# A sixteen-head attention loop on TensorE: one score in each step in place of two in each even step

**Profiler page.** The page is one execution under the profiler, slowest core; times in us unless marked ns, Lnnn a source line. Parts: engine busy times, 40 slices in busy tenths (PEclk is TensorE's granted clock), DMA queues, the critical chain, the costliest instruction groups (busy, mean ns, idle before and its releaser), DMA issues. The chain is left out here.

```text
span 3871.3 us, 64184 instructions
## 1 busy us (share of the span) xinstructions
PE 2797.9 (72%) x22261; PEld 1744.1 (45%) x22261; DVE 2614.4 (68%) x5832; ACT 1779.5 (46%) x3174; POOL 1620.8 (42%) x2248
## 2 busy tenths in 40 slices
PE   5869367776595668678588867687756788677946
PEld 4769212221595347557333335333334333354535
DVE  4645578886555863363388849688858788586768
ACT  2423246666321324344246653366643466645633
POOL 7655522220445223233356640256631466503743
PEclk9879679999697769879789989599978799897977
DMA  7123232220232012102122200122100222000000
GB/s 194 46 71 98 53 99 89 77 73 2 91 91 67 1 51 72 28 8 72 55 82 77 82 2 1 67 84 78 41 1 8 93 76 76 18 1 1 1 3 20
DMA packets 220978, 207.97 MB, mean 54 GB/s; under 512 B 49672, under 2 KB 197832, under 8 KB 219897
## 3 DMA queue, kind: packets, MB, share of 16 engines
q1 hardware_dynamic: 208376, 178.69, 14.3%
q0 software_dynamic: 12288, 25.19, 2.1%
HBM read 103.94 MB, written 97.91 MB: 52 GB/s over the span
## 5 line engine op out<-in xcount | busy, mean ns | idle before, releaser
L1036 DVE TENSOR_REDUCE l0b_negm<-l0b_ps_s 128x2 f32<-128x1024 f32 x256 | 304.2, 1220 | 55.4 <-PE l0b_ps_s L760 54.4
L850 ACT ACTIVATE l0b_E<-l0b_ps_t 128x1024 f32<-128x1024 f32 x242 | 247.8, 1024 | 124.2 <-PE l0b_ps_t L742 124.1
L1036 DVE TENSOR_REDUCE l2b_negm<-l2b_ps_s 128x2 f32<-128x256 f32 (+3 forms) x256 | 197.0, 819 | 30.9 <-PE l2b_ps_s L765 30.7
L850 ACT ACTIVATE l2a_E<-l2a_ps_t 128x768 f32<-128x768 f32 (+1 forms) x182 | 160.3, 881 | 118.2 <-PE l2a_ps_t L742 117.4
L850 ACT ACTIVATE l3a_E<-l3a_ps_t 128x768 f32<-128x768 f32 (+1 forms) x182 | 160.3, 881 | 117.1 <-PE l3a_ps_t L742 116.3
L1036 DVE TENSOR_REDUCE l3a_negm<-l3a_ps_s 128x2 f32<-128x256 f32 (+3 forms) x256 | 196.7, 818 | 17.2 <-PE l3a_ps_s L765 17.0
L1036 DVE TENSOR_REDUCE l2a_negm<-l2a_ps_s 128x2 f32<-128x256 f32 (+3 forms) x256 | 196.5, 817 | 15.6 <-PE l2a_ps_s L765 15.5
L850 ACT ACTIVATE l2b_E<-l2b_ps_t 128x768 f32<-128x768 f32 (+1 forms) x182 | 160.2, 880 | 99.2 <-PE l2b_ps_t L742 98.3
L937 POOL TENSOR_SCALAR_AFFINE_SELECT l2b_E<-l2b_E 128x256 f32<-128x256 f32 x256 | 99.8, 406 | 140.9 <-ACT l2b_E L850 140.0
L937 POOL TENSOR_SCALAR_AFFINE_SELECT l2a_E<-l2a_E 128x256 f32<-128x256 f32 x256 | 100.7, 407 | 135.8 <-ACT l2a_E L850 133.5
L937 POOL TENSOR_SCALAR_AFFINE_SELECT l3a_E<-l3a_E 128x256 f32<-128x256 f32 x256 | 100.7, 407 | 134.0 <-ACT l3a_E L850 131.7
(11 more groups left out here) (1016 smaller groups left out, 8545.8 us busy)
## 6 DMA issues: line engine op xcount, KB each, us to landing
room_up<-l0b_stack SPq DMA_DIRECT2D x32, 192.0 KB
room_down<-l0b_stack SPq DMA_DIRECT2D x32, 192.0 KB
room_up<-l2a_stack SPq DMA_DIRECT2D x32, 192.0 KB
room_down<-l2a_stack SPq DMA_DIRECT2D x32, 192.0 KB
room_up<-l2b_stack SPq DMA_DIRECT2D x32, 192.0 KB
room_down<-l2b_stack SPq DMA_DIRECT2D x32, 192.0 KB
room_up<-l3a_stack SPq DMA_DIRECT2D x32, 192.0 KB
room_down<-l3a_stack SPq DMA_DIRECT2D x32, 192.0 KB
```

Of the source, the lines that this page charges most:

```text
L850: act.activation(probs(n % 3, c, 0)[:, 2 * p:2 * p + 2, :], scores_room(T)[:, :, 0:width[c]], ACT.Exp, scale=scale).then_inc(probs_ready.s ...
L1036: e = dve.tensor_reduce(negm[:, qt, :, j], ps_s[n % 2][:, :, off:off + keys[qt]], AX.X, ALU.max, negate=True)
```

**Timings so far.**

- median of 3 runs: 3861.87 us
- profiled execution: 3873.07 us
- its span: 3871.3 us
- PE busy: 2797.9 us (72%)
- DVE busy: 2614.4 us (68%)
- ACT busy: 1779.5 us (46%)
- POOL busy: 1620.8 us (42%)
- plain scores of `l0b`, first to last start: 498.5 to 920.5 us
- plain scores of `l2a`: 1938.5 to 2260.8 us
- plain scores of `l2b`: 2471.6 to 2797.6 us
- plain scores of `l3a`: 3017.1 to 3338.4 us

**Task.**

```python
# l0b
scores = jnp.einsum('hbqd,hbkd->hbqk', Q, K)
atten = jax.nn.softmax(scores, axis=-1)
out = jnp.einsum('hbqk,hbkd->hbqd', atten, V).reshape(b, s, -1)
y = out + x                       # then normalised over tokens and channels
...
# l2a, l3a (with rotary q and k), l2b (without)
scores = jnp.einsum('bhqd,bhkd->bhqk', q, k) * scale
scores = jnp.where(causal, scores, -jnp.inf)
attn = softmax(scores)
ctx = jnp.einsum('bhqk,bhkd->bhqd', attn, v)
return ctx.transpose(0, 2, 1, 3).reshape(B, S, D) @ Wo + bo
```

**Change tried.** PE issues `scores(T + 3 * L)` in every step, odd ones too, behind the transposed score and ahead of the values. Before, both scores of a pair were issued in the even step. The order on the other engines, the buffers and all waits are as they were.

```diff
                 if 0 <= T < ALL:
                     scoresT(T, b, g, l)
-                if T % 2 == 0 and 0 <= T + 3 * L < ALL:
+                if 0 <= T + 3 * L < ALL:
                     scores(T + 3 * L)
-                    scores(T + 3 * L + 1)
                 if T % 2 == 1 and 0 <= T - 3 < ALL:
                     values((T - 3) // 2)
                 for what, n in spare_uses(b, g, l):
                     spare(what, n)
```

**Predicted.** The loop was taken as bound by one scoring buffer, the next transposed score waiting for the last exponential. Overruns of 12, 35 and 25 us less 29 relief and 25 credit gave +18 us: 3880 us, range 3825 to 3925.

**Effect.** Slower: a run takes 0.8% more time than it did.

The kernel with one score in each step takes 3892.66 us (median of 4 runs, 3891.62 to 3896.82), against 3863.97 us before (4 runs): 28.7 us slower by the medians. The ratio on record is 1.008, 95% interval 1.0067 to 1.0092, which is 26 to 36 us. The profiled execution took 3892.59 us.

The account below looks back on a forecast made before the run.

Parts of the forecast that it names:

- a score costs 0.21 us of PE: In each odd step, the moved score adds 0.21 us of PE time, estimated 0.25 us in causal stages with mask matmuls.
- plain odd steps overrun by 0.09 and 0.12 us: 128 first-stage odd steps overrun by 0.09 us, 12 us in all; 288 causal ones by 0.12 us, 35 us.
- odd steps with a spare product: Some 208 odd steps also carry a spare product, have no room, and cost 0.12 us more each, 25 us.
- about 128 even steps with a product are relieved: Even steps carrying a projection, value or maximum product lose a score and save 0.21 to 0.25 us each, 29 us.
- most of PE's waits for DVE's maxima go: Of about 59 us of PE's waits before scores in four stages, nearly all go; 25 us credited, many being hidden.
- The step that failed: The pair's second score asks for its buffer a step later; this was counted only as relieving PE's waits, 25 us credited.
- The sum: Over the four stages, overruns of 12, 35 and 25 us against relief of 29 and credit of 25: net +18 us.
- the term for the plain odd steps of the first stage: 128 odd steps of the first stage overrun by 0.09 us each, 12 us.
- the relief of the even steps: About 128 even steps with a product save 0.21 to 0.25 us each, 29 us.
- The rival: All waits for DVE are on the path, DVE runs without gaps: credit 59 us or more, about 3835 us; faster 0.30.

**Why the prediction was right, and what it left out.**

The measured outcome: with one score in each step the kernel is 28.7 us slower (3892.66 against 3863.97 us, ratio 1.008, 1.0067 to 1.0092). The main cause is that the moved score is work of PE in a step that was already full or nearly so. The steps of the loop alternate: in an odd step PE makes a transposed score, the value matmuls (1.07 us in the first stage) and often a transpose, all before the next transposed score may follow. A score put in there delays the next exponential by its own length: a full odd step went from 1.91 to 2.13 us in the first stage and from 1.86 to 2.08 us in a causal one. Where PE had room, it cost little (1.51 to 1.54 us). With both scores of a pair in the odd step the plain one grew further, to 1.75 us, and the kernel took 4055.26 us, though a lower clock and new waits for DVE are part of that sum. The even steps gave back less than the odd ones took: in the first stage 0.94 us for 1.57 us in a batch. A second cause sits in one step of the two stages with rotary q and k and is worth 9 to 12 of the 28.7 us. The clock is no cause: the four stages were granted 0.93, 0.94, 0.93 and 0.94 of it before and 0.95, 0.93, 0.94 and 0.95 after.

- **That the kernel would be slower, by 18 us, 3880 us with a range of 3825 to 3925.** It was slower by 28.7 us, at 3892.66 us, inside the range and forecast with a chance of 0.51 as the likeliest side. The forecast change was short by a third.
- **That a score costs 0.21 us of PE, 0.25 us in causal stages.** Right in the full odd steps: 0.21 to 0.22 us in both kinds of stage, and 0.28 us in some causal ones.
- **That plain odd steps overrun by 0.09 and 0.12 us.** Near in causal stages (0.09 to 0.12 us), too high in the first stage, which grew by 0.03 us. The room was read from the modelled end of the values, but the next matmul started before that end: 1.53 us from one transposed score to the next, with values that end, by the model, 0.07 us later.
- **That odd steps with a spare product (a transpose or a projection in the shared buffer) pay fully.** Right in most of them, 0.21 to 0.28 us. Some paid nothing or half: one step with a transpose back stayed at 1.85 us (in the causal stage without rotation), and one with the transpose of the maxima went from 1.46 to 1.58 us. Some without a product paid too: in the step before a group's sums are read ACT reads the sums ahead of its next exponential, so the later values delay it by 0.21 us (1.52 to 1.73 us).
- **That about 128 even steps with a product are relieved by 0.21 to 0.25 us each.** Right for the first projection of a batch (1.98 to 1.76 us and 1.93 to 1.65 us), and too much in sum: in the rotary stages the projection of k stayed at 1.97 us and that of the swapped k at 2.00 us in one of them (1.90 to 1.80 us in the other).
- **That most of PE's waits for DVE's maxima go, but only a part counts.** The waits fell from 15.6 to 5.3 us and from 14.4 to 4.6 us in the two stretches looked at, and the kernel still became slower. One of them, in an even step of the stage without rotation, was on the path: the step fell from 2.81 to 1.24 us. That stage did not gain or lose in sum (350.5 to 353.3 us before, 351.7 and 351.9 us after), as other steps of it grew.
- **The step that failed: that a later score costs DVE nothing.** The sum had the later score only as a relief for PE. In the rotary stages PE leaves the product of the swapped keys in a buffer that several products share, and DVE empties it behind the row maximum of a certain odd step. That step's score now comes one step later, DVE idles 0.85 us for it, and PE's next transpose waits 1.00 us for the buffer. The interval grew from 2.10 to 3.04 us, in ten places of the kernel. With the second score of that one pair issued early again, everything else as changed, PE waited 0.34 us, the interval was 2.10 us and the kernel took 3880.64 us, 12.0 us less (9.3 us by the distances from the kernel before).
- **The size of the sum.** Without that wait 16.7 to 19.4 us of loss remain, close to the 18 us of the sum. That is partly luck: the term for the plain odd steps of the first stage was three times too large, and the relief of the even steps was too large as well.
- **The rival, that PE's freed waits let the kernel reach 3835 us.** It did not happen: plain even steps kept their 1.24 and 1.51 us to the hundredth, and most odd steps grew.

By stages: with the two rotary stages alone changed the kernel was 17.9 us slower (13 to 26), with the first stage alone 2.4 us (1 to 9). The third causal stage was not changed by itself; five traces show no difference in it (351.8 us on average with pairs and with single scores). So about 8 of the 28.7 us have no place among the stages; they lie within the intervals of the three runs, and where they come from stays open.

**What to carry to other kernels.**

When two engines hand over in a fixed rhythm, do not even out the number of instructions in each step but the time: find the step that already fills the period and keep movable work out of it. Read the room of a step from the start of the next matmul and its wait, not from a modelled end. And for each instruction that is issued later, look at what the consumer has queued behind it: here a buffer was emptied behind a maximum that had to wait for it, and one pair in each of ten batches made 9 to 12 of 28.7 us.

**What the runs showed of the hardware beyond that.**

With TensorE's value matmuls made shorter (bf16 in place of fp32, 0.41 us for 1.07 us) and nothing else changed, the kernel took 135 us more (3995.18 against 3860.53 us): the granted clock of the whole execution was 0.737, where the profile of the kernel before has 0.851, and in one stretch of the first stage 0.61 for 0.96, though PE was still busy for 269.55 of 350 us there. In the same kernel with single scores, PE ran the short values, waited 0.90 us and then 0.56 us for the exponential, and then went on at 1.2 GHz with transposed scores of 0.61 us for 0.39 us.

The second surprise is how exactly most steps repeat: nearly all intervals of the same code agree to 0.01 us between traces. The exceptions are stretches at the lower clock. The first stage as a whole took 439.5 and 450.8 us in two traces of the same code; in the longer one three batches had a granted clock of 0.91, 0.97 and 0.91 and took 56.9, 54.3 and 57.1 us, where batches at 1.00 took 52.2 to 52.8 us. So for a change of 10 us a single profile is a poor measure unless the granted clock of the stretches is compared first, and a table of steps is a good one.
